# Moving the scaling of the softmax denominators from VectorE to ScalarE in a gated cross-attention layer

### What is the reference?

```python
q = ln @ Wq + bq
k, v = jnp.split(kv_input @ Wkv + bkv, 2, axis=-1)      # 589 rows per batch
sim = jnp.einsum('bhid,bhjd->bhij', q * DH ** (-0.5), k)
attn = jax.nn.softmax(sim, axis=-1)
out = jnp.einsum('bhij,bhjd->bhid', attn, v)
x = x + jnp.tanh(g_xattn[0]) * (out.transpose(0, 2, 1, 3).reshape(b, -1, INNER) @ Wo + bo)
...
x = x + jnp.tanh(g_ffn[0]) * ffn(layernorm(x))          # top-2 of 8 experts and a shared branch
```

### What does the change do?

ScalarE multiplies the four denominators of a unit by 1 / S_P (2^-14) right after the unit's last exponential, into `shrunk`. VectorE takes one reciprocal of `shrunk`, where it took a reciprocal of `denom` and multiplied it by S_P. One semaphore, `denom_ready`, takes the place of `recip_done`.

```diff
--- before.py
+++ after.py
@@ -138,7 +138,7 @@
         probs = w_att[:, 0:2 * QT * PADDED].rearrange("p (a t k c) -> p a t k c", a=2, t=QT, k=KT)
         shift = sb("shift", [P, 2 * QT])
         denom = sb("denom", [P, 2 * QT])
-        recip = sb("recip", [P, 2 * QT])
+        shrunk = sb("shrunk", [P, 2 * QT])
         scaled = sb("scaled", [P, 2 * QT])
 
         halves = sb("halves", [P, 2, QT, KT, 2, P], F16)
@@ -198,7 +198,7 @@
         prep_lo = sem("prep_lo")
         w_hi_done, w_lo_done = sem("w_hi_done"), sem("w_lo_done")
         scores_ready, shift_ready = sem("scores_ready"), sem("shift_ready")
-        exp_done, recip_done, scaled_ready = sem("exp_done"), sem("recip_done"), sem("scaled_ready")
+        exp_done, denom_ready, scaled_ready = sem("exp_done"), sem("denom_ready"), sem("scaled_ready")
         hi_pool, hi_act, lo_done = sem("hi_pool"), sem("hi_act"), sem("lo_done")
         ctx_turned, ctx_kept = sem("ctx_turned"), sem("ctx_kept")
         landed = [[sem(f"landed{p}{t}") for t in range(QT)] for p in range(2)]
@@ -439,6 +439,12 @@
                 act.wait_ge(shift_ready, u * QT + t + 1)
                 act.activation(e, e, ACT.Exp, scale=-1.0, bias=shift[:, c], accum_out=denom[:, c]).then_inc(exp_done, 1)
 
+            def denominators(u, p):
+
+                c = slice(p * QT, p * QT + QT)
+                act.wait_ge(exp_done, u * QT + QT)
+                act.activation(shrunk[:, c], denom[:, c], ACT.Copy, scale=1.0 / S_P).then_inc(denom_ready, 1)
+
             def high(u, t, p):
                 act.wait_ge(scaled_ready, u + 1)
                 if not isinstance(u, int) or u > 1:
@@ -493,6 +499,7 @@
                 if ahead:
                     for t in range(2, QT):
                         exponentials(u + 2, t, p)
+                    denominators(u + 2, p)
 
 
             with act.Fori(0, BATCH) as b:
@@ -502,6 +509,7 @@
                                     b * (KT * INNER) + ((s * PREP + c) // 2 * INNER + c % 2 * SEQ), KB, c)
                         if (s, c) in ((0, 2), (1, 2)):
                             exponentials(0, b * 2 + s, 0)
+            denominators(0, 0)
             for n in range(MEDIA_JOBS):
                 at = (n // 2 * KT + QT) * INNER + n % 2 * SEQ
                 values_high(QUERY_JOBS + TOKEN_JOBS + n, at, REST, n)
@@ -509,6 +517,7 @@
                 exponentials(1, t, 1)
                 if t == 1:
                     high(0, QT - 1, 0)
+            denominators(1, 1)
             act.wait_ge(sums_ready, 1)
             act.activation(o_bias[:, 0:1], ps_sums[:, 0:1], ACT.Identity,
                            bias=cols[:, C_BO:C_BO + 1]).then_inc(act_step, 1)
@@ -671,10 +680,8 @@
             def row_recip(u, p):
 
                 c = slice(p * QT, p * QT + QT)
-                dve.wait_ge(exp_done, u * QT + QT)
-                dve.reciprocal(recip[:, c], denom[:, c]).then_inc(recip_done, 1)
-                dve.wait_ge(recip_done, u + 1)
-                dve.tensor_scalar(scaled[:, c], recip[:, c], S_P, None, ALU.mult).then_inc(scaled_ready, 1)
+                dve.wait_ge(denom_ready, u + 1)
+                dve.reciprocal(scaled[:, c], shrunk[:, c]).then_inc(scaled_ready, 1)
 
             def low(u, t, p):
 
```

### What did one profiled run look like?

One profiled execution on the slowest core, in us unless ns is written; L12 is line 12 of the kernel. 1 busy time (PEld: TensorE's weight loads), 2 busy tenths in 40 slices (PEclk: granted clock), 3 DMA queues, 4 the chain that ended last, 5 costly groups with the idle time before them and its releaser, 6 DMA issues.

```text
span 243.5 us, 6604 instructions
## 1 busy us (share of the span) xinstructions
PE 231.0 (95%) x2212; PEld 154.5 (63%) x2212; DVE 212.9 (87%) x504; ACT 161.8 (66%) x305; POOL 91.9 (38%) x121
## 2 busy tenths in 40 slices
PE   7999999989999999999989899889999999999992
PEld 2845455657677767767767677548657565656562
DVE  2589989989999999999998988892989998878786
ACT  2389799477877777987847676555664665665651
POOL 7400000421444422344429333198756921131310
PEclk9799999999999999999999999999999999999999
DMA  6980000086656775667595559752000000100001
GB/s 227 415 386 3 1 1 0 0 149 142 146 129 144 158 174 131 143 148 142 133 172 130 133 129 132 172 122 53 4 0 3 0 0 3 43 0 0 0 1 43
DMA packets 71546, 23.81 MB, mean 98 GB/s; under 512 B 67758, under 2 KB 71015, under 8 KB 71399
## 3 DMA queue, kind: packets, MB, share of 16 engines
q1 hardware_dynamic: 71328, 23.47, 40.6%
q10 hardware_dynamic: 199, 0.09, 0.1%
HBM read 6.26 MB, written 0.52 MB: 28 GB/s over the span
## 4 chain that ended last, share of the span: by engine, by line
PE 54%; DVE 26%; issue 8%; ACT 8%; POOL 2%; DVEq 1%; ACTq 0%; POOLq 0%
PE ps_o L912 7%; PE ps_s L912 7%; PE ps_s L914 6%; PE ps_s L913 6%; PE ps_o L914 6%; PE ps_o L913 6%; DVE x_tok L849 6%; DVE halves L683 5%; DVE v_lo L826 5%; ACT g_hi L538 4%; PE ps_t L1016 3%; DVE w_att L668 3%; PE ps_t L919 2%; PE ps_t L912 2%; PE ps_t L914 2%
## 5 line engine op out<-in xcount | busy, mean ns | idle before, releaser
L302 POOL TENSOR_SCALAR halves<-w_att,scaled 128x590 f16<-128x590 f32 x48 | 43.0, 912 | 100.7 <-DVE scaled L677 63.8
L440 ACT ACTIVATE w_att<-w_att,shift 128x589 f32<-128x589 f32 (+1 forms) x64 | 49.8, 780 | 29.5 <-DVE w_att L668 29.4
L683 DVE SCALAR_TENSOR_TENSOR halves<-w_att,scaled,halves 128x590 f16<-128x590 f32 x64 | 53.9, 862 | 1.1 <-POOL halves L302 1.1
L668 DVE TENSOR_SCALAR_CACHE_REDUCE w_att<-ps_s 128x589 f32<-128x589 f32 (+1 forms) x64 | 48.9, 765 | 3.6 <-PE ps_s L914 3.0
L912 PE MATMUL ps_o<-pt,v_hi 118*128 118x128 f16 x256 | 47.3, 220 | 2.2 <-DMA pt<-halves 2.0
L914 PE MATMUL ps_o<-pt,v_lo 118*128 118x128 f16 x256 | 46.9, 219 | 0.0
L913 PE MATMUL ps_o<-pt,v_hi 118*128 118x128 f16 x256 | 46.9, 219 | 0.0
L912 PE MATMUL ps_s<-kv_hi,g_hi 128*128 (+2 forms) x128 | 37.0, 290 | 0.6 <-DVE w_att L668 0.6
L913 PE MATMUL ps_s<-kv_lo,g_hi 128*128 (+2 forms) x128 | 36.9, 288 | 0.0
L533 ACT ACTIVATE v_hi<-ps_s 128x512 f32<-128x512 f32 x36 | 21.5, 597 | 22.1 <-PE ps_s L914 21.9
L914 PE MATMUL ps_s<-kv_hi,g_lo 128*128 (+2 forms) x128 | 31.1, 289 | 0.0
(11 more groups left out here) (169 smaller groups left out, 494.9 us busy)
## 6 DMA issues: line engine op xcount, KB each, us to landing
w_s<-in_w_ffn SPq DMA_DIRECT2D x1, 3456.0 KB, 15.5
pt<-halves SPq DMA_TRANSPOSE x64, 2.8
x_tok<-in_x SPq DMA_DIRECT2D x2, 256.0 KB, 4.9
w_att<-in_wk_t SPq DMA_DIRECT2D x1, 512.0 KB, 4.6
w_att<-in_wq_t SPq DMA_DIRECT2D x1, 512.0 KB, 5.9
w_att<-in_wv_t SPq DMA_DIRECT2D x1, 512.0 KB, 7.0
pt<-in_L_xattn_Wo SPq DMA_DIRECT2D x1, 512.0 KB, 7.8
out<-x_tok SPq DMA_DIRECT2D x1, 256.0 KB, 2.3
```

The source lines that it names most:

```text
L302: pool.tensor_scalar(halves[:, p, t, :, 0, 0:KB], probs[:, p, t, :, :], scaled[:, p * QT + t:p * QT + t + 1], 1.0, ALU.mult, ALU.mult).the ...
L440: act.activation(e, e, ACT.Exp, scale=-1.0, bias=shift[:, c], accum_out=denom[:, c]).then_inc(exp_done, 1)
L668: dve.tensor_scalar(w_att[:, bass.ds((p * QT + t) * PADDED, KEYS)], ps_s[bank][:, 0:KEYS], -EXP_SCALE, None, ALU.mult, ALU.min, accum_out= ...
L683: dve.scalar_tensor_tensor(halves[:, p, t, :, 1, 0:KB], probs[:, p, t, :, :], scaled[:, p * QT + t:p * QT + t + 1], halves[:, p, t, :, 0, ...
```

### How long did it take before?

| | before |
|---|---|
| median of 3 runs | 245.51 us (244.96 to 246.49) |
| the profiled execution | 245.32 us |
| its span | 243.5 us |
| TensorE busy | 231.0 us (95%) |
| VectorE busy | 212.9 us (87%) |
| ScalarE busy | 161.8 us (66%) |
| GpSimd busy | 91.9 us (38%) |
| mean granted TensorE clock | 0.993 |

### What did the forecast say?

The prediction took TensorE to bound the attention loop, unchanged at 7.14 us a turn. It summed 245.51 - 0.20 (last unit) - 0.20 (first unit) + 0.05 (unrolled turn) to about 245.2 us, range 243.8 to 246.3 us.

### Faster or slower?

New time over old: 1.0113, so slower.

| | before | after |
|---|---|---|
| median | 245.35 us (244.88 to 246.49, 6 runs) | 248.26 us (247.47 to 249.46, 6 runs) |
| ratio, 95% interval | | 1.0113 (1.008 to 1.0145) |
| the profiled execution, its span | 245.32 us, 243.5 us | 247.47 us, 245.7 us |
| VectorE, ScalarE, GpSimd busy | 212.9, 161.8, 91.9 us | 211.8, 164.7, 88.0 us |
| one turn of the hardware loop, from its second on | 7.14 us | 7.53 us |

The kernel is 1.1% slower. It was forecast 0.3 us faster, and 246.3 us was the upper end of the range.

What follows compares the result with a forecast made beforehand.

Steps and rivals of the forecast that it cites:

- TensorE set the pace of the loop: Attention loop: its path runs through TensorE's score products and transposes, TensorE busy 13.97 of 14.00 us; 7.14 us a turn stays.
- the change's effect in the loop: Hardware loop: the added 0.25 us on ScalarE fits the slack, so the change gains or loses almost nothing there.
- 0.48 us of slack: In the loop, from the last accumulator read by 102.93 us to the reciprocal's start at 103.41 us.
- ScalarE's copy and handover: ScalarE, each unit: copy of four columns about 0.20 us, plus some 0.05 us waiting on its own last exponential.
- The handover of 0.7 us: Strongest way to end slower: handover through ScalarE costs about 0.7 us, VectorE waits where exponentials end late; 246.4 us.
- the one unrolled turn where VectorE waits for ScalarE: Unrolled turn at 117.85 us: 0.25 us added and 0.20 us removed, a loss of about 0.05 us.
- 0.20 us gained at the last unit: Last unit's factors, 157.10 to 157.47 us, lie on the path; GpSimd and VectorE wait for them: 0.20 us gained.
- 0.20 us gained at the first unit: First unit's factors, at 45.7 us, are placed like the last unit's: 0.20 us more gained.
- a loop that follows VectorE: Way to a real gain: the loop follows VectorE after all, most of 3.2 us over 16 units shows; 243 us.

### Why was the prediction wrong?

The main cause: with VectorE's product gone the factors come 0.2 us earlier, GpSimd therefore starts the third of its three tiles ahead of VectorE's first low half instead of behind it, and whichever of the two starts second is held up. VectorE's low half grew from 0.83 to 1.25 us, the DMA transpose behind it starts later, TensorE waits for the transposed tile, and each turn of the loop takes 7.53 us instead of 7.14. From the reciprocal that starts at 60.5 us seven turns took 50.0 us before (60.53 to 110.56) and 52.7 us after (60.58 to 113.26); these 2.7 us are more than the whole growth of the span, 2.2 us. Behind them the changed kernel is 0.5 us quicker (132.4 us to the end of the span against 132.9).

That this is the cause, and not a companion, is shown by holding back GpSimd's third tile until the second row extreme is done: the changed kernel with this wait alone took 244.76 us against 248.26 us, with the low half at 0.83 us and 7.12 us a turn. The same wait in the kernel before gave 245.00 us, and the kernel before without it took 245.93 us beside them. With the order fixed the medians do not tell the change from none; the traces of that pair show it 0.5 us quicker behind the loop (132.6 us against 133.1), as they do without the wait.

The Trainium skill, "SBUF — State Buffer", section "Who interferes with whom", says that a VectorE instruction with two SBUF inputs contends with a GpSimd instruction that reads SBUF. Its section "Summary: rules for kernel authors" adds that the second one to issue is blocked until the first has finished. The trace agrees: the low half reads two tensors in SBUF and takes 0.83 or 1.25 us, GpSimd's three tiles take 2.24 or 2.82 us, by who was first, while the second row extreme, which reads PSUM, takes 0.77 us in both kernels while GpSimd is running. And where VectorE is second, its low half ends 0.62 to 0.63 us behind the end of GpSimd's third tile, wherever it started: it took 0.90, 1.25 and 1.37 us when it started 0.27, 0.62 and 0.75 us ahead of that end (in the kernels with product and added tensor, with the change, and with the product put back in place).

Step by step:

- The forecast had TensorE set the pace of the loop. That was right as far as the chain of waits went, but incomplete. Its 7.14 us a turn stood on a DMA transpose that landed only just in time: in one turn the low half ended at 99.00 us, 2.7 us to landing and about 0.4 us more, which is the lag seen after the change, make 102.1, and TensorE used the tile at 102.22. By this estimate the slack around the loop was 0.1 us.
- The forecast put the change's effect in the loop at almost nothing and kept 7.14 us a turn. This is the step that failed: a turn took 7.53 us, and the term that the sum held at nothing measured 2.7 us over seven turns. The step asked whether the factors could come too late (0.48 us of slack) and did not ask what starts when they come earlier. Before the change GpSimd's three tiles were released by the factors, 0.09 us after the product ended, in each loop turn, though the profile names TensorE's transposes as releaser in most of them. From the loop's second turn on the third tile would have started only 0.05 us behind VectorE's low half. In its first turn it started ahead, and that turn took 7.74 us.
- The forecast gave ScalarE's copy and handover about 0.25 us. That was right: the accumulator's read ended at 97.06 and the copy at 97.29, 0.23 us. The handover of 0.7 us that was named as the strongest way to end slower did not happen; the kernel ended slower in another way.
- It saw about 0.05 us lost at the one unrolled turn where VectorE waits for ScalarE. There the wait grew from 0.19 to 0.42 us, and the turn that ends there took 7.30 us instead of 7.29. The forecast took nothing from the other unrolled turns, but from the first unrolled unit's reciprocal to the last unit's the kernel took 46.20 us instead of 46.54, 0.34 us less.
- It saw 0.20 us gained at the last unit. That was nearly right: from its reciprocal to the end of the span there were 86.40 us before (157.10 to 243.5) and 86.24 us after (159.46 to 245.7), 0.16 us less.
- It saw 0.20 us gained at the first unit. GpSimd's first tile did start 0.28 us behind that unit's reciprocal instead of 0.47, but the gain went no further: the next unit's reciprocal waits for ScalarE, 0.44 us after the change and 0.20 us before, and came 7.15 us behind the first instead of 7.10.
- As the way to a real gain it named a loop that follows VectorE, with up to 3.2 us. Leaving out VectorE's product and nothing else cost 0.7% (247.73 us against 245.93, interval 0.3 to 1.0%), with the same 1.25 us low half and 7.53 us turns. VectorE's busy time was not what bound the loop; its position against GpSimd was.

Each half of the change is enough to upset the order. With ScalarE's copy kept and a product by 1.0 put back on VectorE behind the reciprocal, in place, the kernel took 248.42 us (1.0% more), and the order changed from turn to turn: 7.72 us where GpSimd was first, 7.15 us where VectorE was. Why the copy moves the low half by those 0.05 us stays open.

### What carries over to other kernels?

When a small operation is removed from an engine with a tight schedule, look up what its result releases, and on which shared path the released work will then run: here 0.2 us saved on VectorE moved a GpSimd tile ahead of a VectorE operation and cost 0.4 us a turn. Two groups that the diff does not touch and that change in opposite directions (912 to 830 ns, 862 to 898 ns) were the mark of the swap here. Where the order of two engines matters, fix it with a wait on the engine that can afford it (in the kernel before this took the loop's first turn from 7.74 to 7.28 us), and in an experiment add no tensor ahead of those that a DMA reads or writes.

### What did the runs show of the hardware?

- VectorE's low half and GpSimd's high halves, both reading SBUF, hold each other up until the one that started first has ended: a low half that started second ended 0.62 to 0.63 us behind GpSimd's tile in three kernels. A difference of 0.05 us in who starts first decides between 0.84 and 1.37 us for the one and 2.82 and 2.24 us for the other, even from one turn to the next of the same execution.
- 32 bytes of unused SBUF ahead of the source and the target of a DMA transpose raised its time to landing from 2.8 to 3.3 us and the kernel's time by 3.2% (253.09 us). Which of the two addresses does it, or whether another of the tensors that moved with them does, was not tried.
- The changed kernel with a product and a tensor of 32 bytes added ahead of them showed the same 3.3 us and took 252.81 us; with the product in place and no tensor added it took 248.42 us.
